# Two decoder layers on Trainium2: a six-slot weight ring, 32-column value products in the first self attention, and a new order of its array work

## The chip, the cores and the metric

The kernel runs on all 8 cores of one Trainium2 chip. Each core computes 128 of the 1024 output rows (one of 4 sequences, one of its two tiles of 128 tokens in the last layers) and talks to no other core. The metric is the device time of the slowest core in microseconds (us), the median of a few runs.

## The reference, cut to what matters

Two post-norm decoder layers over x [4, 256, 512] with a context [4, 64, 512]. After each of six sublayers stands `x = layernorm(x + f(x))`: self attention, cross attention, a mixture feed-forward, and the same three again. The change touches the first two.

```python
# L0 self attention: 32 heads of 16, one shared key/value head, causal
q = (x @ wq_w.T + wq_b).reshape(b, t, 32, 16)
k1 = x @ wk_w.T + wk_b            # [b, t, 16]
v1 = x @ wv_w.T + wv_b            # [b, t, 16]
weights = softmax(where(causal, einsum('bhqd,bkd->bhqk', q, k1) / 4, -inf))
out = einsum('bhqk,bkd->bqhd', weights, v1).reshape(b, t, 512) @ wo_w.T + wo_b
# L0 cross attention: 32 heads of 128, 8 key/value heads over 64 context keys
q, k = rmsnorm(x @ Wq.T) * q_norm_w, rmsnorm(ctx @ Wk.T) * k_norm_w
out = softmax(q k^T / sqrt(128) + mask) @ (ctx @ Wv.T) @ Wo.T
```

## The kernel before, in words

Each core computes its whole sequence (two tiles of 128 tokens) up to the second self attention. Projections are made at nearly float32 accuracy: every operand is split into a rounded part ("high", float32r) and a rest ("low"), and `products` (L48 to L56) issues three matmuls for one product, high by high, high by low, low by high. So an operand costs one rounding copy (ScalarE, or VectorE for some) and one subtraction (VectorE or GpSimd).

**The weight ring.** `Stream` (L69 to L187) streams all weights in batches of 1 MB (4 chunks of 128x512 float32). The raw ring has RAW = 4 slots (L74) of one batch, the ring of split halves SPLIT = 4. `load` (L113) runs on SyncE's queue in the order of `weight_batches` (L1823): batch 0 a0_q, 1 a0_o, 2 x0_q0, 3 x0_q1, 4 and 5 x0_k0, x0_k1, 6 and 7 x0_v0, x0_v1, 8 x0_o0, 9 x0_q2, 10 x0_o1, 11 x0_q3, and on. Batch b goes to slot b % RAW, so it waits until batch b - RAW is used up: a split batch by the last subtraction of its four chunks (L121, L122), a raw one by its last matmul (L125). `build` issues the inputs of the first attention, then the first RAW batches, then the late inputs (bias and x), seven constants (ctx_raw among them) and the inputs of both mixtures, then the rest (L1917 to L1931).

**L0 self attention** (`l0_self_attention`, L290 to L666). Per group c of 8 heads (four groups) the queries are made (`query`, 12 matmuls into bank XB), rounded by ScalarE (`query_high`, L404), the rest made by VectorE (`query_low`, L408), spread by selection matrices into a stacked layout (`stack`, two parts, L576) and copied out (`stack_out`, L417). A group has UN = 6 units: two for the first 128 queries (4 heads by 128 keys) and four for the second (2 heads by 256 keys), each 128x512 numbers; UB = 24 units in all. One unit goes through all engines:

- TensorE `scores(u)` (L605, L608) into SB[u % 3];
- VectorE `maxima(u)` (L484); ScalarE the exponentials with their sums (L455), 4 of 128 columns or 2 of 256; VectorE the reciprocals (L515); GpSimd the scaling of a_pb (L387);
- TensorE `transpose(u)` (L617), four blocks into TB[u % 2]; ScalarE copies the block out as the high part a_pth (L445) and VectorE subtracts for the low part a_ptl (L519);
- TensorE `attend(u)` (L620): all 128 columns of the stationary values are filled (vdh, vdl: the 16 value columns repeated in four strips), three matmuls of 512 columns, or six of 256, into OB.

Every engine runs its own written-out loop over steps u, and its queue is strictly in order. At step u TensorE issues scores(u), transpose(u - 4), attend(u - 6), and a query or a stack at u % 6 = 1, 3, 5 (L637 to L659). ScalarE: the copy of unit u - 5, the exponentials of u, a query_high at u % 6 = 1, a stack_out at 4 and 5. VectorE: reciprocals u - 1, a_ptl of u - 5, maxima u + 1. When a group's outputs are complete, ScalarE and VectorE take them out strip by strip, 4 instructions of 32x128 each (a_oh L477, a_ol L535). Beside this, `beside` (L347) spreads the splits of a0_o and x0_q0 over steps 5 to 19 (VectorE L152, GpSimd L164). The output projection is `project` (L547): chunks 0 to 2 of token tile 0 at step 24, of tile 1 at step 26, the last chunk of tile 0 at step 28, and the last of tile 1 in `finish` (L661). The last thing ScalarE and GpSimd do in this stage is the split of x0_q1 (L479, L397).

**Into L0 cross attention** (`l0_cross_attention`, L686). TensorE (L807 to L820): the context keys `context(pe, 0)` (L741, 16 matmuls of 512 columns from raw weights, the halves of a bank's rows, bank 3), `before.finish`, the context values `context(pe, 1)` (bank 4), the transposes of the normed rows of both tiles (L239), then the first query product. ScalarE: x_ksq (L890), x_vn (L892), then xT_high (L246). GpSimd: krs (L996), then the inverse roots n_rs of the norm (L232). VectorE: `boundary` (L268), that is y + acc of tile 0, its moments, normalise, the same of tile 1, with the low parts between. Then eight groups of 4 heads follow, in which `values` (L797) uses matmuls with a 64-column stationary operand, and scores(0) and values(0) use banks 3, 4 and 5.

Of the kernel before, what the change touches and what calls it, by code (L numbers as in the profile page):

```python
# [22 lines left out]
P = 128  # L23
# [16 lines left out]
Programs = namedtuple("Programs", "sync gpsimd scalar vector tensor output finish begun",  # L40
                      defaults=(None, None))
# [27 lines left out]
class Stream:  # L69
# [4 lines left out]
    CHUNKS, RAW, SPLIT = 4, 4, 4  # L74
# [215 lines left out]
def l0_self_attention(own, k, a):  # L290
# [21 lines left out]
    STRIPS = 4  # L312
    v_rows = sb("v_rows", [P, NT, STRIPS * HD0])
    vdh, vdl = sb("vdh", [P, 2, 2, P], R), sb("vdl", [P, 2, 2, P], R)
# [8 lines left out]
    pth, ptl = sb("pth", [P, 2, 4, P], R), sb("ptl", [P, 2, 4, P], R)  # L323
# [3 lines left out]
    STRIP = 2 * HD0  # L327
# [3 lines left out]
    def strips(t, odd):  # L331
        return t[:, :, odd].rearrange("p k (s r) -> p k s r", r=STRIP)[:, :, :, odd * HD0:(odd + 1) * HD0]

    values = v_rows[:].rearrange("p k (s r) -> p k s r", r=HD0)

    def strip_parts(qt, c):
        for i in range(STRIPS):
            rows = slice(i * STRIP, (i + 1) * STRIP)
            yield OB[qt][rows, i * P:(i + 1) * P], rows, slice(qt * P, (qt + 1) * P)

    m = semaphores(k, "a0", "cst cst2 kv_in x_in0 x_in1 kv_hi kv_lo x_hi x_lo kv_made kv_done kf_hi kd_done "
                   "vt_ready vt_out cst_split zeroed picks vd_hi vd_lo q_ready q_hi q_lo st_ready st_out s_ready "
                   "max_done exp_done inv_done p_done t_ready t_hi t_lo o_ready o_hi o_lo y_ready y_done bias_done")
# [27 lines left out]
    def gpsimd(pool):  # L371
        for t in (kd, pick_h, pick_l, vdh, vdl):
            last = nc.gpsimd.memset(f32(t[:]), 0.0)
# [45 lines left out]

    def scalar(act):  # L420
        act.wait_ge(m.kv_in, 16)
        nc.scalar.activation(kvh[:], kvraw, ACT.Copy).then_inc(m.kv_hi, 1)
        for kts, arrived in zip(halves(), x_in):
# [10 lines left out]
        stack_out(act, 0, 0)  # L434
        act.wait_ge(m.vt_ready, 1)
        nc.scalar.activation(v_rows[:], OB[0][:, 0:NT * P].rearrange("p (t n) -> p t n", t=NT)[:, :, STACK:],
                             ACT.Copy).then_inc(m.vt_out, 1)
        stack_out(act, 0, 1)
        for u in range(UB + 8):
            if 5 <= u < UB + 5:  # L440
                i = u - 5
                act.wait_ge(m.t_ready, i + 1)
                if i >= 2:
                    act.wait_ge(m.o_ready, i - 1)
                nc.scalar.activation(pth[:, i % 2], TB[i % 2][:].rearrange("p (n q) -> p n q", q=P),  # L445
                                     ACT.Copy).then_inc(m.t_hi, 1)
# [18 lines left out]
            if u == 1:  # L465
                act.wait_ge(m.vt_out, 1)
                act.wait_ge(m.zeroed, 1)
                for odd in range(2):
                    last = nc.scalar.activation(strips(vdh, odd), values, ACT.Copy)
                last.then_inc(m.vd_hi, 1)  # L470
# [16 lines left out]
    def vector(dve):  # L487
# [22 lines left out]
        for u in range(UB + 8):  # L510
            if 1 <= u < UB + 1:
# [10 lines left out]
            if u + 1 < UB:  # L522
                maxima(dve, u + 1)
            if u < UB and u % UN == 1 and u // UN + 1 < NCH:
                query_low(dve, u // UN + 1)
            if u == 2:
# [1550 lines left out]
```

## Time and profile before

| | |
|---|---|
| median of 3 runs (lowest, highest) | 555.79 us (555.24, 568.59) |
| the profiled execution's own time | 554.44 us |
| span of its slowest core (first to last instruction) | 552.6 us |
| spans of the 8 cores | 546.1 to 552.6 us |
| TensorE, weight loads, VectorE, ScalarE, GpSimd busy | 477.2, 404.5, 288.3, 305.7, 316.3 us |

The span is that of one core; the 1.8 us between it and the execution's own time lie around it. Times in the rows below count from the span's start. Self attention of layer 0 runs to 91.6 us, the way into cross attention to about 109 us, the eight groups of cross attention to 227 us; the rest is the mixture and layer 1.

### The profile page before, as it was taken

The page shows a single profiled execution, that of the slowest core. Times are in us where ns is not written, and L with a number is a line of the kernel's source. Part 1 is how long each engine was busy: PE and PEld are TensorE (multiplying, and loading weights), DVE is VectorE, ACT ScalarE, POOL GpSimd, SP SyncE. Part 2 cuts the span into 40 slices and gives each one's busy share as a digit, 9 for nine tenths or more (in the row PEclk, how much of TensorE's full clock was granted, in tenths as well). Part 3 has the DMA queues.
Part 4 walks back from the last instruction along what each step waited for, and adds up shares of the span by engine and source line. Part 5 has one row for each costly group of instructions (what it writes and reads, how often), then busy time and mean ns, then how long its engine had stood idle before and what let it go on. Part 6 is the DMA issues. An engine that isn't in the chain of part 4 may idle for free.

```text
span 552.6 us, 8403 instructions; the slowest of 8 cores (546.1 to 552.6 us)
## 1 busy us (share of the span) xinstructions
PE 477.2 (86%) x2910; PEld 404.5 (73%) x2910; DVE 288.3 (52%) x643; ACT 305.7 (55%) x834; POOL 316.3 (57%) x282
## 2 busy tenths in 40 slices
PE   2788786699999996757999899999878999999964
PEld 1677673277777774535999799999756999999853
DVE  2378865236555556475256764645636254454533
ACT  2599973156555555132368577677641285666730
POOL 2176754026555559174059687786862076666862
PEclk9989999799999999785999999999989999999987
DMA  7951020714444445311104234324350056444100
GB/s 197 312 154 65 14 77 9 312 59 161 157 170 158 166 163 206 116 34 49 72 1 152 94 138 153 123 107 153 103 200 2 1 168 267 177 154 154 75 0 20
DMA packets 12825, 67.59 MB, mean 122 GB/s; under 512 B 2672, under 2 KB 3184, under 8 KB 5232
## 3 DMA queue, kind: packets, MB, share of 16 engines
q1 hardware_dynamic: 12784, 67.06, 34.3%
q8 instruction: 23, 0.38, 0.2%
q14 instruction: 18, 0.15, 0.1%
HBM read 66.80 MB, written 0.26 MB: 121 GB/s over the span
## 4 chain that ended last, share of the span: by engine, by line
PE 68%; DVE 11%; ACT 8%; POOL 5%; issue 4%; DMA 2%; SPq 1%; POOLq 0%; ACTq 0%; DVEq 0%
PE bank L54 44%; PE bank L1738 5%; POOL w_low L164 4%; PE bank L803 2%; PE bank L793 2%; PE bank L1760 2%; ACT a_pb L455 2%; ACT w_high L150 2%; DMA w_raw<-in_a_wq 1%; DVE a_ol L1416 1%; PE bank L832 1%; PE bank L617 1%; PE bank L264 1%; PE bank L258 1%; DMA w_raw<-in_x_wv 1%
## 5 line engine op out<-in xcount | busy, mean ns | idle before, releaser
L164 POOL TENSOR_TENSOR w_low<-w_raw,w_high 128x512 fp32r<-128x512 f32 x159 | 203.6, 1302 | 53.6 <-ACT w_high L150 53.5
L150 ACT ACTIVATE w_high<-w_raw 128x512 fp32r<-128x512 f32 x152 | 87.2, 632 | 5.3 <-DMA w_raw<-in_a_wq 5.2
L54 PE MATMUL bank<-xT_high,w_high 128*128 128x256 f32 (+1 forms) x176 | 51.4, 292 | 4.3 <-DVE w_low L167 4.2
L54 PE MATMUL bank<-xT_low,w_high 128*128 128x256 f32 (+1 forms) x176 | 50.9, 289 | 0.0
L54 PE MATMUL bank<-xT_high,w_low 128*128 128x256 f32 (+1 forms) x176 | 50.8, 289 | 0.0
L1288 POOL TENSOR_TENSOR a_pb<-a_pb,a_rinv 128x512 f32<-128x512 f32 (+1 forms) x32 | 25.8, 827 | 43.1 <-DVE a_rinv L1403 43.0
L1592 POOL TENSOR_TENSOR x_pb<-x_pb,x_rinv 128x640 f32<-128x640 f32 x16 | 20.1, 1253 | 37.5 <-DVE x_rinv L1701 37.5
L1341 ACT ACTIVATE a_pb<-bank,a_nmax 128x256 f32<-128x256 f32 x64 | 26.5, 419 | 25.8 <-DVE a_nmax L1395 24.6
L54 PEld LDWEIGHTS bank<-xT_high,w_high 128*128 128x128 f32 x176 | 34.3, 195 | 5.1 <-DVE w_low L167 4.5
L387 POOL TENSOR_TENSOR a_pb<-a_pb,a_rinv 128x512 f32<-128x512 f32 x24 | 25.0, 1040 | 20.1 <-DVE a_rinv L515 20.0
L54 PE MATMUL bank<-w_high,a_oh 128*128 128x512 f32 x72 | 30.2, 420 | 5.0 <-DVE a_ol L1417 5.0
L54 PEld LDWEIGHTS bank<-xT_low,w_high 128*128 128x128 f32 x176 | 34.3, 195 | 0.2
L54 PEld LDWEIGHTS bank<-xT_high,w_low 128*128 128x128 f32 x176 | 34.3, 195 | 0.0
L1738 PE MATMUL bank<-x_xT,w_raw 128*128 128x128 f32 x256 | 31.0, 275 | 0.0
L1738 PEld LDWEIGHTS bank<-x_xT,w_raw 128*128 128x128 f32 x256 | 30.3, 192 | 0.0
L455 ACT ACTIVATE a_pb<-bank,a_nmax 128x128 f32<-128x128 f32 (+1 forms) x64 | 26.3, 424 | 5.0 <-DVE a_nmax L484 4.6
L54 PE MATMUL bank<-w_low,a_oh 128*128 128x512 f32 x72 | 28.8, 401 | 0.0
L54 PE MATMUL bank<-w_high,a_ol 128*128 128x512 f32 x72 | 28.7, 399 | 0.0
L54 PE MATMUL bank<-w_high,xT_high 128*128 128x512 f32 (+1 forms) x68 | 28.4, 418 | 0.0
L935 DVE TENSOR_REDUCE x_qv<-x_q 128x4 f32<-128x512 f32 x16 | 10.6, 663 | 32.9 <-ACT x_q L860 32.9
L232 POOL TENSOR_TENSOR n_rs<-n_ve,minus_half 128x1 f32<-128x1 f32 x10 | 5.5, 548 | 38.1 <-DVE n_ve L214 38.1
L54 PE MATMUL bank<-w_high,xT_low 128*128 128x512 f32 (+1 forms) x68 | 26.9, 395 | 0.0
(287 smaller groups left out, 1403.3 us busy)
## 6 DMA issues: line engine op xcount, KB each, us to landing
w_raw<-in_x_wq SPq DMA_DIRECT2D x16, 1024.0 KB, 5.2
w_raw<-in_x_wo SPq DMA_DIRECT2D x16, 1024.0 KB, 5.5
w_raw<-in_a_wo SPq DMA_DIRECT2D x9, 1024.0 KB, 4.9
w_raw<-in_a_wq SPq DMA_DIRECT2D x8, 1024.0 KB, 5.2
w_raw<-in_x_wk SPq DMA_DIRECT2D x3, 1024.0 KB, 4.9
w_raw<-in_x_wv SPq DMA_DIRECT2D x3, 1024.0 KB, 4.9
w_raw<-in_f_w SPq DMA_DIRECT2D x2, 1024.0 KB, 4.8
w_raw<-in_a_wk SPq DMA_DIRECT2D x1, 1024.0 KB, 4.9
```

The source lines that it names most:

```text
L54: last = nc.tensor.matmul(out, lhsT, rhs, start=start and i == 0, stop=stop and i == len(passes) - 1, skip_group_check=cover)
L150: self.nc.scalar.activation(self.high[:, slot, c], raw, ACT.Copy).then_inc(self.m.high_act, 1)
L164: self.nc.gpsimd.tensor_tensor(self.low[:, slot, c], raw, f32(self.high[:, slot, c]), ALU.subtract).then_inc(self.m.low_pool, 1)
L387: nc.gpsimd.tensor_tensor(pv, pv, rinv[:, u % PBUF, 0:n].unsqueeze(2).to_broadcast([P, n, wd]), ALU.mult).then_inc(m.p_done, 1)
L455: last = nc.scalar.activation(pv[:, i], SB[u % 3][:, i * wd:(i + 1) * wd], ACT.Exp, bias=nmax[:, u % PBUF, i:i + 1], accum_out=rsum[:, u % ...
L793: last = nc.tensor.matmul(SB[:, at:at + CTX], qT[:, h, t * P:(t + 1) * P], kT[:, u % QUARTER, u // QUARTER], start=True, stop=True)
L803: last = nc.tensor.matmul(UB[i][half_rows(j), :], vT[:, u % QUARTER, u // QUARTER], w.raw_chunk(f"x0_o{u}", 2 * i + j), start=True, stop=True)
L1288: last = nc.gpsimd.tensor_tensor(pv, pv, rinv[:, p % 2, :, q:q + 1].to_broadcast([P, 2, S - q * P]), ALU.mult)
L1341: last = nc.scalar.activation(pb[:, p % 2, j, q, q * P:], score(j, q), ACT.Exp, bias=nmax[:, p % 2, j, q:q + 1], accum_out=rsum[:, p % 2, ...
L1592: nc.gpsimd.tensor_tensor(pb[:, p % 2], pb[:, p % 2], rinv[:, p % 2].unsqueeze(2).to_broadcast([P, 2, KEYS]), ALU.mult).then_inc(m.p_done, 1)
L1738: last = nc.tensor.matmul(QB[p % 2][:, h * P:(h + 1) * P], weights[:, kt * HD:(kt + 1) * HD], xT[:, kt], start=kt == 0, stop=kt == KT - 1)
L1760: last = nc.tensor.transpose(bank, pb[:, p % 2, j, at:at + n], k.ident[:])
```

## The change

- RAW becomes 6, so that six batches can lie in the ring, and x0_k0 and x0_k1 are loaded with the first four.
- The values of L0 self attention are kept as plain float32 in vd [128, 2, 2, 32] (32 columns: one strip for even, one for odd heads), and the transposed probabilities as plain float32 in pt. `attend` issues one matmul for each head and key tile, with a 32-column stationary operand, into the 32 rows of OB that belong to it: 4 matmuls of 128 columns in every unit. The low parts a_ptl, a_vdl and their subtractions are gone; the copy out of TB is made by ScalarE for units with u % 3 = 0 and by VectorE for the others.
- OB now holds a group's outputs as 128x128, so a_oh and a_ol are one instruction each instead of four; a_ol moves a step later.
- TensorE's loop issues scores(u + 1) at step u, queries at u % 6 = 0, stacks at 2 and 4; ScalarE's stack_out are at 3 and 5. VectorE's order becomes copy, maxima(u + 1), reciprocals(u - 1).
- The context keys are computed in the loop, half at step 20 and half at step 22, into bank 7 (the bank of the queries). The banks of the context transposes change; scores(0) of cross attention takes over the wait for vt_out from values(0).

The other lines of the diff move the allocation of the context tiles and of semaphores.

```diff
-    CHUNKS, RAW, SPLIT = 4, 4, 4
+    CHUNKS, RAW, SPLIT = 4, 6, 4
...
+    STRIP = 2 * HD0
+    STRIPS = P // STRIP
+    vd = sb("vd", [P, NT, 2, STRIP])
+    pt = sb("pt", [P, 2, 4, P])
...
+    def by_act(u):
+        return u % 3 == 0
+    def copied(pe, u):
+        on_act = sum(by_act(i) for i in range(u + 1))
+        if on_act:
+            pe.wait_ge(m.out_act, on_act)
+        if u + 1 - on_act:
+            pe.wait_ge(m.out_dve, u + 1 - on_act)
...  (scalar)
+        for odd in range(2):
+            last = nc.scalar.activation(vd[:, :, odd, odd * HD0:(odd + 1) * HD0],
+                                        OB[0][:, 0:NT * P].rearrange("p (t n) -> p t n", t=NT)[:, :, STACK:STACK + HD0],
+                                        ACT.Copy)
+        last.then_inc(m.vd_out, 1)
-            if 5 <= u < UB + 5:
+            if 5 <= u < UB + 5 and by_act(u - 5):
...
-                elif u % UN in (4, 5):
-                    stack_out(act, c, u % UN - 4)
+                elif u % UN in (3, 5):
+                    stack_out(act, c, u % UN // 4)
...
-                for bank, rows, cols_ in strip_parts(qt, c):
-                    last = nc.scalar.activation(oh[rows, c, cols_], bank, ACT.Copy)
-                last.then_inc(m.o_hi, 1)
+                nc.scalar.activation(oh[:, c, qt * P:(qt + 1) * P], OB[qt][:, 0:P], ACT.Copy).then_inc(m.o_hi, 1)
...  (vector)
+            if 5 <= u < UB + 5 and not by_act(u - 5):
+                i = u - 5
+                dve.wait_ge(m.t_ready, i + 1)
+                if i >= 2:
+                    dve.wait_ge(m.o_ready, i - 1)
+                nc.vector.tensor_copy(pt[:, i % 2], TB[i % 2][:].rearrange("p (n q) -> p n q", q=P)).then_inc(
+                    m.out_dve, 1)
+            if u + 1 < UB:
+                maxima(dve, u + 1)
             if 1 <= u < UB + 1:
...
-            if 5 <= u < UB + 5:
-                i = u - 5
-                dve.wait_ge(m.t_hi, i + 1)
-                nc.vector.tensor_tensor(ptl[:, i % 2], TB[i % 2][:].rearrange("p (n q) -> p n q", q=P),
-                                        f32(pth[:, i % 2]), ALU.subtract).then_inc(m.t_lo, 1)
...  (tensor, attend)
-                last = products(nc, out, [(vdh[:, kt, odd], vdl[:, kt, odd], pth[:, u % 2, kt::kts],
-                                           ptl[:, u % 2, kt::kts])], start=v in (0, 2) and kt == 0,
-                                stop=v in (1, UN - 1) and kt == kts - 1, cover=True)
+                for i in range(n):
+                    odd, strip = divmod(j + i, STRIPS)
+                    last = nc.tensor.matmul(OB[qt][strip * STRIP:(strip + 1) * STRIP, 0:P], vd[:, kt, odd],
+                                            pt[:, u % 2, i * kts + kt], start=odd == 0 and kt == 0,
+                                            stop=odd == 1 and kt == kts - 1, skip_group_check=True)
...  (tensor, the loop)
+        scores(0)
+        stack(0, 1)
         for u in range(UB + 6):
-            if u < UB:
-                scores(u)
-                if u == 0:
-                    stack(0, 1)
+            if u + 1 < UB:
+                scores(u + 1)
...
-                if u % UN == 1:
+                if u % UN == 0:
                     query(c)
-                elif u % UN in (3, 5):
+                elif u % UN in (2, 4):
                     stack(c, u % UN // 4)
+            if u in (UB - 4, UB - 2):
+                pe.wait_ge(m.st_out, 2 * NCH)
+                context_keys(pe, (u - UB + 4) // 2)
...  (l0_cross_attention)
-    KB, VB, KTB, VTB = k.ps[3], k.ps[4], k.ps[2], k.ps[7]
+    KB, VB, KTB, VTB = k.ps[7], k.ps[4], k.ps[2], k.ps[3]
...
+            pe.wait_ge(k.cst_in, k.CST)
...
-        context(pe, 0)
         before.finish(pe)
-        context(pe, 1)
+        context(pe, 1, range(KT))
```

## Rows read from the trace of the kernel before

**Rows 1.** The page: the chain that ended last, by engine.

```profile
PE 68%; DVE 11%; ACT 8%; POOL 5%; issue 4%; DMA 2%; SPq 1%; POOLq 0%; ACTq 0%; DVEq 0%
```

**Rows 2.** Chain of waits after the loop (start us, us, what).

```profile
87.19 0.27 ACT a_oh L477
...
89.04 4.96 POOL w_low L164 x4
...
94.02 5.86 DMA w_raw<-in_x_wv
...
100.01 5.78 PE bank L741 x16
...
108.23 0.66 PE bank L239 x4
108.89 2.80 PE bank L54 x12
```

**Rows 3.** SyncE's queue, its weight loads (start us, us, issues).

```profile
5.87 3.18 SPq L130 DMA_DIRECT2D w_raw<-in_x_wq  x2
...
70.75 23.59 SPq L130 DMA_DIRECT2D w_raw<-in_x_wv  x2
```

**Rows 4.** Busy us by stretch (x instructions), granted clock, DMA share, GB/s.

```profile
37.20:51.10 13.90, 12.24 (x89) 10.84 (x88) 10.44 (x25) 12.53 (x48) 10.06 (x10) 1.00 0.17 67
51.10:65.30 14.20, 12.42 (x89) 10.82 (x88) 11.96 (x30) 13.22 (x50) 9.94 (x10) 1.00 0.21 76
65.30:74.30 9.00, 5.37 (x41) 4.64 (x40) 7.23 (x19) 7.90 (x30) 5.88 (x6) 1.00 0.26 91
74.30:87.20 12.90, 12.43 (x79) 10.49 (x79) 7.28 (x17) 6.15 (x19) 4.44 (x3) 1.00 0.05 20
...
91.60:100.00 8.40, 0.04 (x1) 0.02 (x1) 5.06 (x11) 0.00 (x0) 4.43 (x5) 0.65 0.48 178
100.00:105.90 5.90, 5.89 (x18) 1.87 (x19) 0.00 (x0) 0.09 (x1) 0.00 (x0) 0.64 0.66 279
```

**Rows 5.** TensorE's timeline over one step: scores, transposes, values, stack.

```profile
59.56 0.29 PE L605 MATMUL bank<-a_caus,ident_r 128*128 128x256 f32 x1
...
59.98 0.63 PE L617 MATMUL bank<-ident,a_pb 128*128 128x128 f32 x4
60.37 0.37 PE L54 MATMUL bank<-a_pth,a_vdh 128*128 128x256 f32 x1
...
61.16 0.28 PE L581 MATMUL bank<-a_qh,a_pick_h 128*128 128x256 f32 x1
...
61.63 0.40 PE L605 MATMUL bank<-a_caus,ident_r 128*128 128x512 f32 x1
```

**Rows 6.** One turn's groups by line (xcount, busy us, mean ns, idle).

```profile
L519 DVE TENSOR_TENSOR a_ptl<-bank,a_pth 128x512 fp32r<-128x512 f32 x6 | 4.1, 678 | 0.1
...
L445 ACT ACTIVATE a_pth<-bank 128x512 fp32r<-128x512 f32 x6 | 3.6, 607 | 0.0
...
L535 DVE TENSOR_TENSOR a_ol<-bank,a_oh 32x128 fp32r<-32x128 f32 x8 | 2.3, 287 | 1.1 <-ACT a_oh L477 0.9
```

**Rows 7.** The chain in cross attention: eight 64-column matmuls.

```profile
121.67 1.87 PE bank L803 x8
```

**Rows 8.** Instructions of two lines: duration ns min/median/max, first and last start.

```profile
L617 PE MATMUL bank<-ident,a_pb x96: 270/272/447, 28.6 to 83.7; 128*128 128x128 f32 x96
...
L803 PEld LDWEIGHTS bank<-w_raw,x_vT x64: 132/137/137, 121.6 to 213.6; 128*64 128x64 f32 x64
L803 PE MATMUL bank<-w_raw,x_vT x64: 592/592/644, 121.6 to 214.1; 128*64 128x512 f32 x64
```

**Rows 9.** TensorE after the loop, the context keys.

```profile
87.09 3.65 PE L741 MATMUL bank<-w_raw,ctx_raw 128*64 128x512 f32 x16
```

**Rows 10.** VectorE in the norm ahead of cross attention.

```profile
95.53 0.55 DVE L218 TENSOR_SCALAR acc<-acc,n_mv,n_rs 128x512 f32<-128x512 f32 x1 [0.87 <-POOL n_rs L232]
...
97.65 0.15 DVE L214 TENSOR_SCALAR n_ve<-n_mv 128x1 f32<-128x1 f32 x1
```

More of the change, by code:

```diff
@@ L36 @@
 MASKED = -1e30
[L40 to L41 removed]
+Programs = namedtuple("Programs", "sync gpsimd scalar vector tensor output finish begun context_keys",
+                      defaults=(None, None, None))
 def f32(ap):
@@ L326, in l0_self_attention @@
     YB = (SB[0], SB[1])
-    STRIP = 2 * HD0
     HALF = KT // 2
     bias_kv, scale_kv, sign_k, low_k = (cols[:, NCH + i:NCH + i + 1] for i in range(4))
[L331 to L339, printed above, removed]
     m = semaphores(k, "a0", "cst cst2 kv_in x_in0 x_in1 kv_hi kv_lo x_hi x_lo kv_made kv_done kf_hi kd_done "
-                   "vt_ready vt_out cst_split zeroed picks vd_hi vd_lo q_ready q_hi q_lo st_ready st_out s_ready "
-                   "max_done exp_done inv_done p_done t_ready t_hi t_lo o_ready o_hi o_lo y_ready y_done bias_done")
+                   "vt_ready vd_out cst_split zeroed picks q_ready q_hi q_lo st_ready st_out s_ready "
+                   "max_done exp_done inv_done p_done t_ready out_act out_dve o_ready o_hi o_lo y_ready y_done bias_done")
     x_in = (m.x_in0, m.x_in1)
@@ L371, in gpsimd @@
     def gpsimd(pool):
-        for t in (kd, pick_h, pick_l, vdh, vdl):
+        for t in (kd, pick_h, pick_l, vd):
             last = nc.gpsimd.memset(f32(t[:]), 0.0)
@@ L515, in vector @@
                 nc.vector.reciprocal(rinv[:, i % PBUF, 0:n], rsum[:, i % PBUF, 0:n]).then_inc(m.inv_done, 1)
[L516 to L523 removed]
             if u < UB and u % UN == 1 and u // UN + 1 < NCH:
                 query_low(dve, u // UN + 1)
[L526 to L532 removed]
+            if u >= 8 and (u - 8) % UN in (1, UN - 1):
+                c, qt = (u - 8) // UN, (u - 8) % UN // 4
                 dve.wait_ge(m.o_hi, c * 2 + qt + 1)
[L534 to L536 removed]
+                tok = slice(qt * P, (qt + 1) * P)
+                nc.vector.tensor_tensor(ol[:, c, tok], OB[qt][:, 0:P], f32(oh[:, c, tok]), ALU.subtract).then_inc(
+                    m.o_lo, 1)
             if u + 2 in beside:
@@ L729, in wide, with context @@
         return ap.unsqueeze(2).to_broadcast([ap.shape[0], ap.shape[1], n])
-    def context(pe, which):
+    def context(pe, which, kts):
         bank, ready = ((KB, m.k_ready), (VB, m.v_ready))[which]
         names = [f"x0_{'kv'[which]}{i}" for i in range(HALVES)]
-        for name in names:
-            w.wait_raw(pe, name)
-        for kt in range(KT):
+        if kts[0] == 0:
+            pe.wait_ge(k.cst_in, k.CST)
+            for name in names:
+                w.wait_raw(pe, name)
+        for kt in kts:
             for i, name in enumerate(names):
@@ L742, in context, with context_keys @@
                                         stop=kt == KT - 1)
-        last.then_inc(ready, 1)
+        if kts[-1] == KT - 1:
+            last.then_inc(ready, 1)
+    def context_keys(pe, half):
+        context(pe, 0, range(half * KT // 2, (half + 1) * KT // 2))
     def context_transposes(pe, src, bank, ready):
@@ L787, in scores @@
             pe.wait_ge(m.kt_out, 1)
+            pe.wait_ge(m.vt_out, 1)
         else:
@@ L798, in values @@
         w.wait_raw(pe, f"x0_o{u}")
-        if u == 0:
-            pe.wait_ge(m.vt_out, 1)
         for i in range(PAIRS):
@@ L1883, in build @@
                 n1 = Norm(ctx, k, "n1", k.acc, NT, k.ps[0:2])
-                with ExitStack() as own:
-                    a0, n1.rows_done = l0_self_attention(own, k, a)
                 second_sems = counted(late)
@@ L1888, in build @@
                 n3 = Norm(ctx, k, "n3", k.acc, NT, (k.ps[5], k.ps[1]))
+                context_tiles = l0_context_tiles(early, nc)
+                k.sems, k.taken = early, first_sems
+                with ExitStack() as own:
+                    a0, n1.rows_done = l0_self_attention(own, k, a)
+                k.sems, k.taken = late, second_sems
                 with ExitStack() as own:
```

41 lines of the change are left out of this document (9 added, 32 removed).

## The prediction, made before the changed kernel was run

> **What bounds the kernel now.** I read the chain that ended last first: TensorE holds 68% of it [rows 1]. Then I followed it in order of time. In the eight groups of cross attention and in layer 1 it is TensorE at work. Two stretches differ, and the change touches both: the self attention loop of layer 0, and the way from it into cross attention.
>
> The way into cross attention: call T the end of the last value product (87.2 us, where a_oh begins) and Q the start of the first query product of cross attention after both tiles are normed (108.9). Between them lie 21.7 us [rows 2]. ScalarE takes out a_oh, then rounds x0_q1; GpSimd subtracts its four chunks (4.96 us, to 94.0); only then is slot 3 free, so that x0_v1 can be loaded (5.86 us, to 99.9), and the context values wait for it. SyncE's queue says the same: the two loads of x_wv were issued 23.6 us apart from 70.75 on [rows 3]. TensorE was busy for 0.04 us of 8.4 [rows 4], and its clock was then down: 16 context matmuls took 5.78 us at a granted clock of 0.64, against 3.65 us for the same 16 right behind the loop [rows 2, 4, 9]. That is the lower of its two levels, 1.2 GHz, for most of the stretch.
>
> The loop: steps 8 to 19 are two turns of 13.9 and 14.2 us. In the second ScalarE is busy 13.2, TensorE 12.4, VectorE 12.0 and GpSimd 9.9 us [rows 4]. No engine is full; each in turn waits for the next, ScalarE is nearest to full. Steps 20 to 22 with the last scores take 9.0 us with TensorE busy 5.4, and the rest to T 12.9 us with TensorE busy 12.4 [rows 4]: there TensorE is the bound.
>
> **The ring.** Six slots let x0_v0 and x0_v1 wait for a0_q and a0_o, which are used up in the first half of the loop, so the load at 94.0 leaves the path. Two more MB lie in the first loads. They are issued behind the four batches there and ahead of the bias, x, the constants and the mixture's inputs. Two issues at that place took 3.2 us [rows 3], and x0_v0's wait for a0_q comes later than these; the first of the displaced data (x, bias, ctx_raw) is used at step 20 or later. Nothing waits, 0; at worst the 2 MB share bandwidth with the first chunks. Later loads run further ahead; no wait of a compute engine for a later load stands in the chain, so 0 there too.
>
> **The way into cross attention, worked out.** From T: a_oh is one instruction of 0.27 instead of four (1.1), so the subtractions that began 1.85 after T begin at T + 1.0 and end at T + 6.0. In the trace the first tile's normalising starts 1.53 after their end (95.53 after 94.00 [rows 2, 10]): T + 7.5, done 8.05. VectorE needs 2.27 from that start to the second tile's moments (97.80 [rows 10]): T + 9.8. Meanwhile TensorE has done `finish` (0.27 and 0.29 for the last a_oh and a_ol, three matmuls of 0.23, and the gaps: 1.5) and the context values (3.65 [rows 9]), to T + 5.2, then waits for the norm; transposes (0.66) and rounding (0.6) of tile 0 end at about T + 9.4. Then low part 0.69, normalise 0.55, transposes 0.66 [rows 2]: Q at T + 11.8, instead of 21.7. Saved 9.9. TensorE is now idle from T + 5.2 to 8.1 and nearly so to 11.1. Before, 8.4 us of idling was followed by the low level; the 12 query matmuls take 2.8 us at the high one and would take 2.8 more. I take 1.0 of it, between 0 and 2.8: 8.9 saved. What is late next is GpSimd's x0_q1, ahead of the norm's roots. The moved wait for vt_out (scores(0)) is met by a copy that ScalarE makes ahead of the query's; behind it on TensorE would queue the values; 0.
>
> **The loop, engine by engine, for a turn of six units.** ScalarE: 13.2, less four of six copies (0.5 each from start to start, 0.607 long [rows 6]), less three of four a_oh parts twice (0.27 each [rows 2], 1.6): 9.6. VectorE: 12.0, six subtractions of 0.6 (0.678 long) become four copies, taken at the same price, and six a_ol parts of 0.29 go: 9.0 [rows 6]. GpSimd: 9.9, untouched [rows 4]. It now is fuller than both.
>
> TensorE, start to start [rows 5]: scores 0.42 for a unit of 256 keys (0.47 taken for one of 128 keys, with one matmul more), transposes 0.39, values 0.79, a stack of four matmuls 0.47, so 1.42 for the twelve of a query. So a turn was 4 x 0.42 + 2 x 0.47 + 6 x 0.39 + 6 x 0.79 + 0.94 + 1.42 = 12.1. The value products become A. The nearest rows for a narrow stationary operand are the 64-column ones: eight matmuls of 592 ns each went through in 1.87 us, that is two at a time [rows 7, 8]. Four 128-column transposes start about 0.1 apart and last 0.27 each [rows 5, 8], so some 0.165 of a duration is pipeline and a 512-column one occupies 0.43: four pairs are 1.71 and 0.16 is what stands between them and the next form; going in costs about 0.1. With four at a time A is 0.11 + 0.25 = 0.36; with them one behind another as the transposes are, 0.44 + 0.25 = 0.69; I take 0.5. Then a turn is 7.3 + 6 x 0.5 = 10.3, GpSimd 9.9, ScalarE 9.6. Scores a unit ahead let maxima and exponentials start while TensorE still transposes, so waits shrink; I add 0.5: 10.8, or 1.8 a step (before: 2.34). The copies by VectorE now stand ahead of maxima in its queue and wait for the transposes a step back; behind them wait ScalarE's exponentials; with TensorE up to two units ahead this is covered.
>
> Sum: steps 8 to 19: 28.1 becomes 12 x 1.8 = 21.6. Steps 20, 21 and scores(23): TensorE 3 x 0.42 + 2 x 0.39 + 2 x 0.5 + 1.9 for the first half of the context keys = 4.9, with waits 5.2. From there to T TensorE has six transposes 2.3, eight value products 4.0, the second half of the keys 1.9, projections 4.9 (21 matmuls of 512 columns at 0.23, as 12 take 2.80 [rows 2]): 13.1, with waits 13.4. Together 40.2 against 28.1 + 9.0 + 12.9 = 50.0: saved 9.8. The context keys cost 3.8 of these but were 3.65 behind T. The waits added with them (for the constants, and for the query bank's last copy at step 17) are met long before; behind them transposes would queue. By A = 0.36 with GpSimd as the bound (1.65 a step) the loop saves 13.5; by A = 0.69 (1.95) 6.0. Steps 0 to 7 I leave as they are, within 1 either way.
>
> The Trainium skill (TensorEngine Tiling (Array Packing), Tiling Modes) says that switching between tiling modes drains the engine, which speaks against 24 short groups in another mode; the same page (Overview) promises up to four times for 32 columns. The trace agrees with the drain at 0.16 us [rows 7]. With the page's four at a time the loop would save the 13.5 above, without any overlap it is the rivals below.
>
> **Total.** 9.8 + 8.9 = 18.7 us, of the execution's own 554.4 (span 552.6 and 1.8 around it) 535.7. The median of the runs is 1.4 above that execution: 537.0 us. Cross attention and the rest shift as a whole: TensorE is in the chain throughout the eight groups.
>
> **The rivals.**
> - *Only the slot's wait goes.* The loop's pace is one of waits between in-order queues, not of work: it stays at 2.34 a step. For it: before, no engine was over 93% busy. Against: two of the edits shorten ScalarE, the fullest. Saved 8.9 alone: about 547. Chance 0.14.
> - *More goes.* A = 0.36, GpSimd the bound, the clock stays up, steps 0 to 7 shorter by 2: 13.5 + 9.9 + 2 = 25: 530.5 or less. Against: four engines within 15% of each other wait for each other. Chance 0.10.
> - *No overlap of the narrow matmuls.* Each starts when the one before has ended, 0.27 as a transpose lasts [rows 8]: A = 4 x 0.27 + 0.25 = 1.34, a turn 15.3, 30.6 + 6.6 + 19.8 = 57.0 instead of 50.0. Less 8.9: 554. Against: [rows 7]. Chance 0.05.
> - *Slower.* The same place, where the load of each narrow operand is not hidden either (0.14 each, the nearest load's length [rows 8]): A = 4 x 0.41 + 0.25 = 1.9, turn 18.7: 37.4 + 7.7 + 24.3 = 69.4, 19.4 more, less 8.9: 566. The loop and its end take 27.5 + 22 A, so it decides from A = 1.42 on. Against: the eight 64-column loads of 0.137 lay inside the 1.87. Chance 0.04.
>
> **How the numbers follow.** The forecast, 530.5 to 545, has 0.67; 537.0 is its time. The range of 8 in 10 reaches up over the rival with only the slot and down over half of "more goes": 528 to 549. A measurement of this kernel tells about 2% (11.1 us) from no change, so faster needs under 544.7: 0.67 less its edge, 0.10, and a little of the first rival: 0.80. Within 2%: most of the first rival, the third and the edge: 0.16. Slower: 0.04.
>
> **What would show it.** Right: no TensorE wait for x_wv; x0_v1 issued before step 20; the context values at about 3.7 us; T near 77 and Q about 12 after it; a turn near 10.8 with TensorE and GpSimd over 90%; the four value matmuls of a unit taking 0.4 to 0.7 from the last transpose to the next scores; L164 and n_rs in the chain ahead of Q. Wrong: value products above 0.8 a unit; a turn still near 14 with idle engines; the low clock level in the loop; a start of the loop later than 19.9 (then the two MB in front cost); cross attention's groups longer than 13.5 us.

## The result, and the profile of the changed kernel

The changed kernel takes 540.3 us as a median (539.7 to 540.8), the kernel before in the same session 556.1; the ratio is 0.9715 with an interval of 0.9699 to 0.9730. 537.0 was forecast, with a range of 528 to 549. The profiled execution took 540.6 us, its span is 538.8.

The chain that ended last by engine (the page of the changed kernel), to be held against [rows 1]:

```profile
PE 69%; DVE 11%; ACT 7%; POOL 6%; issue 4%; DMA 2%; SPq 1%; POOLq 0%; ACTq 0%; DVEq 0%
```

The shares are almost the same; the change only shows by stretch. Windows of the changed kernel (stretch, then busy us and instructions of each engine, granted clock, DMA share, GB/s): two turns, the loop's end, and the way into cross attention, against [rows 4].

```profile
35.91:47.73 11.82, 11.53 (x111) 8.86 (x107) 10.00 (x23) 9.71 (x39) 10.07 (x10) 1.00 0.69 172
47.73:59.57 11.84, 11.54 (x111) 8.86 (x107) 10.01 (x24) 9.74 (x40) 10.20 (x10) 1.00 0.25 91
69.36:80.55 11.19, 11.12 (x97) 7.70 (x97) 3.23 (x7) 1.04 (x4) 3.54 (x3) 1.00 0.04 14
80.55:92.63 12.08, 6.75 (x28) 3.38 (x29) 7.09 (x15) 4.03 (x8) 7.01 (x7) 0.82 0.33 105
```

A turn of six units takes 11.8 us instead of 13.9 and 14.2. TensorE is busy 98% of it, where it had 88%; no other engine is over 87%. So the loop is now bound by one engine. 10.8 was forecast.

SyncE's queue in the changed kernel (start us, us, issues): both loads of x_wv are now issued within 14.5 us from 36.37 on, in the middle of the loop, not at 94.0 [rows 3].

```profile
36.37 14.50 SPq L130 DMA_DIRECT2D w_raw<-in_x_wv  x2
```

The chain of waits of the changed kernel from T on (start us, us, what), against [rows 2]:

```profile
80.55 0.28 ACT a_oh L475
80.83 0.53 ACT w_high L150
...
81.42 4.97 POOL w_low L164 x4
86.40 0.98 POOL x_krs L997
87.38 0.52 POOL n_rs L232
87.93 0.56 DVE acc L218
88.53 1.13 PE bank L239 x4
...
92.63 3.93 PE bank L54 x12
```

No transfer stands in it any more. GpSimd's four subtractions for x0_q1 lie ahead of the norm's root, as the prediction had it, and Q comes 12.1 us after T (11.8 forecast). The twelve query products then took 3.93 us instead of 2.80. The granted clock says why (windows of the changed kernel): TensorE was busy 1.8 of 4 us from 84 to 88, and then the granted clock is 0.52 from 88 to 92 and 0.63 from 92 to 96, so mostly its lower level of 1.2 GHz.

```profile
84.00:88.00 4.00, 1.81 (x10) 0.36 (x6) 2.85 (x7) 0.60 (x1) 3.89 (x4) 1.00 0.00 0
88.00:92.00 4.00, 1.60 (x7) 1.21 (x8) 3.25 (x7) 0.60 (x1) 0.54 (x1) 0.52 0.84 268
92.00:96.00 4.00, 4.00 (x14) 3.24 (x14) 1.29 (x2) 0.60 (x1) 0.00 (x0) 0.63 0.91 258
```

One core is a thin basis for terms of one or two us: the start of the first scores scatters over the cores from 15.2 to 19.9 us before and from 17.9 to 20.6 after. So I took four marks on each of the eight cores and averaged: S (first scores), T (the first a_oh instruction after the last value product; where a_oh has four parts, the last part's start less 0.84), Q, and the end of the first twelve query products. The same for every kernel of the study, with its ratio to the kernel before. (Of order_back the cores 0 to 3 are taken, since in its profile the other die ran at a lower clock.)

| kernel | S | S to T | T to Q | 12 products | rest | ratio (interval) |
|---|---|---|---|---|---|---|
| before | 18.0 | 66.3 | 21.4 | 3.2 | 440.8 | 1 |
| changed | 19.0 | 59.7 | 11.7 | 4.8 | 441.4 | 0.9715 (0.9699 to 0.9730) |
| ring_five | 18.5 | 67.1 | 12.4 | 4.3 | 440.8 | 0.9853 (0.9818 to 0.9888) |
| ring_four | 18.5 | 59.3 | 20.5 | 3.2 | 440.7 | 0.9863 (0.9828 to 0.9898) |
| order_back | 18.4 | 64.1 | 11.7 | 4.5 | 441.1 | 0.9784 (0.9751 to 0.9818) |
| values_twice | 18.8 | 67.4 | 11.7 | 4.3 | 441.6 | 0.9862 (0.9831 to 0.9893) |
| wide_early | 18.4 | 66.9 | 10.8 | 3.1 | 441.2 | 0.9816 (0.9789 to 0.9843) |
| keys_after | 18.3 | 55.9 | 12.4 | 4.0 | 441.5 | 0.9653 (0.9631 to 0.9674) |
| split_early | 18.5 | 59.0 | 8.2 | 3.6 | 441.6 | 0.9627 (0.9594 to 0.9660) |
| pairs_early | 18.0 | 55.5 | 8.2 | 3.2 | 441.7 | 0.9561 (0.9532 to 0.9590) |
| threes_early | 18.4 | 56.0 | 8.2 | 4.0 | 440.6 | 0.9594 (0.9572 to 0.9615) |
| pairs_keys | 18.6 | 53.0 | 9.8 | 2.9 | 442.8 | 0.9572 (0.9544 to 0.9600) |

By this table the loop gave 6.6 us (1.1 from the scores of unit 0 to those of unit 8, 4.6 from there to those of unit 20, 1.0 from there to T), the way into cross attention 9.7, and 1.6 came back as the low clock in the query products, 1.0 at the start and 0.6 in the rest: 13.1 for the mean of the cores; 13.8 between the slowest cores of the two profiles, 15.8 between the medians of the runs. Below, a ratio is turned into us with 556.

### The profile page after: what moved, and what is told of

Read it like the earlier page. It is cut to its first block, busy times and chain, and to the rows that moved or that the text cites. A ratio compares the mean times of both kernels' runs of the same rounds, so it can differ in the third digit from the quotient of the medians.

```text
span 538.8 us, 8486 instructions; the slowest of 8 cores (534.3 to 538.8 us)
## 1 busy us (share of the span) xinstructions
PE 474.8 (88%) x2982; PEld 395.9 (73%) x2982; DVE 278.4 (52%) x609; ACT 290.0 (54%) x793; POOL 315.8 (59%) x281
## 4 chain that ended last, share of the span: by engine, by line
PE 69%; DVE 11%; ACT 7%; POOL 6%; issue 4%; DMA 2%; SPq 1%; POOLq 0%; ACTq 0%; DVEq 0%
PE bank L54 44%; PE bank L1739 5%; POOL w_low L164 4%; PE bank L805 2%; PE bank L797 2%; ACT w_high L150 2%; PE bank L1761 2%; DMA w_raw<-in_a_wq 2%; DVE a_ol L1417 1%; PE bank L239 1%; PE bank L833 1%; PE bank L625 1%; PE bank L258 1%; PE bank L264 1%; PE bank L610 1%
## 5 line engine op out<-in xcount | busy, mean ns | idle before, releaser
L376 POOL TENSOR_TENSOR a_pb<-a_pb,a_rinv 128x512 f32<-128x512 f32 x24 | 25.4, 1066 | 14.1 <-DVE a_rinv L521 13.9
L246 ACT ACTIVATE xT_high<-bank 128x512 fp32r<-128x512 f32 x9 | 5.4, 598 | 42.3 <-PE bank L239 42.3
## 6 DMA issues: line engine op xcount, KB each, us to landing
w_raw<-in_x_wk SPq DMA_DIRECT2D x3, 1024.0 KB, 18.6
```

The costliest lines, as they stand in the source:

```text
L376: nc.gpsimd.tensor_tensor(pv, pv, rinv[:, u % PBUF, 0:n].unsqueeze(2).to_broadcast([P, n, wd]), ALU.mult).then_inc(m.p_done, 1)
```

## The experiments

**The ring by itself, from both sides.** ring_five is the kernel before with one edit, ring_four the changed kernel with one.

```diff
-    CHUNKS, RAW, SPLIT = 4, 4, 4
+    CHUNKS, RAW, SPLIT = 4, 5, 4      (ring_five, in the kernel before)
-    CHUNKS, RAW, SPLIT = 4, 6, 4
+    CHUNKS, RAW, SPLIT = 4, 4, 4      (ring_four, in the changed kernel)
```

> The kernel before with a ring of five slots instead of four and nothing else (six don't fit beside its four-strip buffers); x0_v1 then waits for x0_q0, which is used up in the loop, instead of x0_q1. Theory: the slot's wait is a part of its own, whatever the loop does. T (start of a_oh) stays at about 87, TensorE waits nowhere for x_wv, Q comes 12.7 after T (11.8 forecast for one a_oh, 0.8 more for four parts, 12.1 measured in the changed kernel), so 8 to 9.5 us less than the kernel before: 547. Rival: the end of the loop or the norm hides part of it; Q - T stays above 15 and less than 6 us are saved.

> The changed kernel with the ring back at four slots and nothing else. Theory: the slot's wait stands by itself. From the first scores to T stays at the changed kernel's 57.6 to 60.3, TensorE waits for x_wv again, Q - T goes from 11.7 to 20 (before: 20.5 with four parts of a_oh, one is 0.8 less): 8 us more, 548. In it is also what the two MB in front cost: if they delay the first scores (mean of the cores 19.0 against 18.0 before), these come back to about 18 here, and only 7 are lost. Rival: with the loop 8 us shorter x0_q1 is late too, its own load or x0_v1's now collides with others, and Q - T is above 22.

Both came out as the theory had it: ring_five took 8.2 us off the kernel before with its loop untouched (67.1 against 66.3), ring_four gave 8.2 us back with the changed loop untouched (59.3 against 59.7). The ring and the loop simply add: 8.2 for the ring, 7.6 for the rest (ring_four against the kernel before), 15.8 together. The chain of ring_four (core 0) shows the old wait again, and that the context values pay for the idling, at 5.45 us instead of 3.6, so that the query products behind them are at full pace:

```profile
79.91 4.97 POOL w_low L164 x4
...
84.90 6.55 DMA w_raw<-in_x_wv
...
91.59 5.45 PE bank L739 x16
...
100.14 2.80 PE bank L54 x12
```

With the ring mended this low stretch doesn't vanish; it moves onto the query products (3.2 to 4.8 us in the mean). Whether the two MB in front cost something at the start stays open: S is 18.0 to 18.6 with four or five slots and 18.3 to 19.0 with six, inside its scatter over the cores.

**The order of TensorE's array.** order_back undoes it, with the places of ScalarE's stack_out that belong to it, and keeps the rest, VectorE's new order too.

```diff
-        scores(0)
-        stack(0, 1)
         for u in range(UB + 6):
-            if u + 1 < UB:
-                scores(u + 1)
+            if u < UB:
+                scores(u)
+                if u == 0:
+                    stack(0, 1)
...
-                if u % UN == 0:
+                if u % UN == 1:
                     query(c)
-                elif u % UN in (2, 4):
+                elif u % UN in (3, 5):
                     stack(c, u % UN // 4)
...  (scalar)
-                elif u % UN in (3, 5):
-                    stack_out(act, c, u % UN // 4)
+                elif u % UN in (4, 5):
+                    stack_out(act, c, u % UN - 4)
```

> The changed kernel with the old order of TensorE's array in the loop (scores in their own step, query at 1, stacks at 3 and 5, ScalarE's copies at 4 and 5); narrow value products, ring and context keys stay as changed. Theory A: the loop of before lost its time to waits between the in-order queues (14.2 us a turn with 12.1 of TensorE work), and the new order took them away: a turn of 13 us or more with TensorE under 92% busy, 2.5 to 5 us more in all (543 to 546). Theory B: what ScalarE lost (four parts of a_oh, four of six copies) took them away, and the order does nothing: a turn stays at 11.8 and the time within 1 us of the changed kernel's 540.3.

Theory A holds: 3.8 us more, and the loop 4.4 longer. A window over one turn (order_back, core 3, columns as above), and TensorE's waits from 36 to 60 us (who waited for whom: us, times, longest):

```profile
38.17:51.61 13.44, 12.04 (x108) 8.84 (x107) 9.59 (x21) 9.89 (x39) 10.93 (x10) 1.00 0.53 158
```

```profile
PE bank L610 <- DVE a_pt L513: 2.4, 4, 0.9
PE bank L625 <- DVE a_ol L528: 1.1, 1, 1.1
```

The turn is 13.44 us with the same products in it, and TensorE waits for the transposed probabilities' copies and for a_ol. In the changed kernel (core 3) the same view has another wait alone, and a short one:

```profile
PE bank L598 <- ACT a_qs L406: 0.6, 2, 0.3
```

**What the narrow products cost.** values_twice issues each of them twice (so that the output of the attention comes out doubled), with as many changes of form as in the changed kernel. A change of form is here the going over from matmuls in full tiles to the 32-column ones and back.

```diff
+            for again in range(2):
                 for kt in range(kts):
                     for i in range(n):
...
```

> The changed kernel with each value product of the self attention of layer 0 issued twice into the same bank (the attention's values come out doubled); the number of changes of form on TensorE stays. Theory A: the narrow products themselves are cheap and the change of form around them is what a unit pays. Then a unit grows by 0.2 us where its four products use four strips and by 0.4 where they use two strips twice: six units 2.0 a turn, 8 us in all with the end of the loop (548). Theory B: the products cost what stands between them and the next scores, 0.36 and 0.56: 3.0 a turn and 12 us in all (552).

8.2 us more, theory A; the turn measured on core 1 is 13.63, so 1.8 longer, against 2.0 expected, and TensorE is busy all of it. The chain of values_twice shows the two kinds of unit (x16 records are eight matmuls, since a plain float32 matmul leaves two):

```profile
63.70 0.57 PE bank L626 x16
...
65.26 1.00 PE bank L626 x16
```

In the changed kernel the same units take 0.36 and 0.56:

```profile
60.62 0.36 PE bank L625 x8
...
61.97 0.56 PE bank L625 x8
```

So four narrow matmuls cost 0.21 us where they go to four strips and 0.44 where they use two strips twice, and 0.12 to 0.15 of each unit is the change of form. wide_early has the same products in full 128-column tiles. It is to be held against split_early (below), whose edit it contains; it also has five ring slots for six, a stationary operand filled up with zeros, and the read-outs a_oh and a_ol in four parts.

```diff
-                for i in range(n):
-                    odd, strip = divmod(j + i, STRIPS)
-                    last = nc.tensor.matmul(OB[qt][strip * STRIP:(strip + 1) * STRIP, 0:P], vd[:, kt, odd],
-                                            pt[:, u % 2, i * kts + kt], ...)
+                last = nc.tensor.matmul(out, vd[:, kt, odd], pt[:, u % 2, kt::kts], ...)
```

> As split_early, with value products in full 128-column tiles: the same plain float32 products, a stationary operand of 128 columns in which each head's 16 value columns stand and the rest are zero, two matmuls of 256 columns a unit or one of 512, and a_oh and a_ol in four parts again; five ring slots. No change of form at all. Theory A: on TensorE these products cost 0.43 us a unit (two passes of 256 columns twice), against 0.76 for the narrow ones with all that the change of form brings: the end of the loop gets 2 us shorter, while the turns stay near 11.8 as VectorE and ScalarE get the parts back (VectorE 10.0 + 1.7, ScalarE 9.7 + 1.6): 533 to 537 in all. Theory B: the narrow form is what made the products cheap: they now cost 0.8 a unit and the loop is as long as before, 544.

Theory A fell: 545.1 us, 10.5 more than split_early, as theory B said. The chain of wide_early:

```profile
47.66 0.86 PE bank L637 x2
...
68.63 0.44 PE bank L622 x4
69.07 0.87 PE bank L637 x4
```

One float32 matmul of 512 columns takes 0.86 us, two of 256 take 0.87, twice what I had put down. Against it the 0.21 of four strips is a quarter and the 0.44 of two strips a half: narrow tiles on different strips do run side by side, four or two at a time. The Trainium skill (TensorEngine Tiling (Array Packing), Overview) promises up to four times for 32 columns; these rows agree. TensorE's own work is what made wide_early slow: 12.8 of a turn of 13.25 us, and its waits from 36 to 60 us are 0.8 in all. VectorE is back at 11.0 and ScalarE at 10.7, with a_oh and a_ol in four instructions again, but neither bounds the turn:

```profile
36.53:49.78 13.25, 12.78 (x80) 10.66 (x79) 11.01 (x24) 10.72 (x43) 9.89 (x10) 1.00 0.27 81
```

**The context keys.** keys_after takes them out of the loop and puts both halves ahead of the context values.

```diff
-            if u in (UB - 4, UB - 2):
-                pe.wait_ge(m.st_out, 2 * NCH)
-                context_keys(pe, (u - UB + 4) // 2)
...
     def finish(pe):
+        pe.wait_ge(m.st_out, 2 * NCH)
+        keys_in[0](pe, 0)
+        keys_in[0](pe, 1)
         project(pe, 1, [NCH - 1])
```

> The changed kernel with both halves of the context keys taken out of the loop and put behind it, in front of the last projection's end and the context values. Theory A: in the loop, where TensorE is 99% busy, they cost their whole 3.7 us, and behind T they fill the 4.6 us in which TensorE waits for the norm: T comes 3.7 earlier, Q - T grows by about 1.0 only, the first query products keep their clock more often: 2.7 to 4 us less than the changed kernel (537). Theory B (the change's reason for moving them): they were on the path before and come back there whole: T 3.7 earlier, Q - T 3.7 longer, time as the changed kernel's 540.

Theory A: 3.4 us less. The loop got 3.8 shorter, T to Q grew by 0.7, the query products gave 0.8 back. So moving the keys into the loop, a part of the change, cost this much: the end of the loop is full on TensorE (11.12 of 11.19 us) and the place behind it is not. The wait there is a new one, though (chain of keys_after, core 6): the keys' squares and sums stand ahead of the tiles' sums in VectorE's queue.

```profile
75.97 3.61 PE bank L742 x16
...
79.60 0.61 ACT x_ksq L894
...
80.24 0.70 DVE x_kss L950
...
81.81 0.69 DVE acc L538
```

**GpSimd's x0_q1 ahead of the norm.** split_early makes this split in steps 20 to 23.

```diff
+            if UB - 4 <= u < UB:
+                w.split_high(act, "x0_q1", u - UB + 4)      (in ScalarE's loop)
+            if UB - 4 <= u < UB:
+                w.split_low(pool, "x0_q1", u - UB + 4)      (in GpSimd's loop)
```

> The changed kernel with the split of x0_q1 (ScalarE's four roundings, GpSimd's four subtractions) moved from behind the loop into its steps 20 to 23. Theory A: GpSimd's 4.97 us for x0_q1 ahead of the roots of the norm is what is late between T and Q. Then n_rs of the first tile comes some 4 to 5 us earlier, TensorE goes from the context values (done 5.3 after T) to the norm's transposes with little idling, Q - T falls from 12.1 to about 8.5, the first query product keeps its clock (2.8 instead of 3.9), and 3.5 to 4.7 us are saved: 536. Theory B: the extra roundings hold up ScalarE's last exponentials, T comes as much later and nothing is won.

Theory A: 4.9 us less, T to Q 8.2, T no later. The chain of split_early (core 0) has no GpSimd, TensorE waits 2.4 us between the context values and the norm's transposes, and the products run at full pace; on four of the eight cores they still took 1.4 to 1.6 us more, so their mean is 3.6:

```profile
80.22 3.61 PE bank L743 x16
...
86.25 0.66 PE bank L239 x4
86.91 2.80 PE bank L54 x12
```

**Fewer changes of form.** pairs_early is split_early with two units' products together; threes_early with three. The larger pt leaves room for five ring slots only.

```diff
-    CHUNKS, RAW, SPLIT = 4, 6, 4
+    CHUNKS, RAW, SPLIT = 4, 5, 4
...
-    pt = sb("pt", [P, 2, 4, P])
+    pt = sb("pt", [P, 4, 4, P])
...
-            if u >= 6:
+            if u >= 7 and u % 2:
+                attend(u - 7)
                 attend(u - 6)
```

> As split_early, with the value products of two units issued together every second step (four buffers for the turned probabilities, five ring slots to make room for them): the same products, half as many changes of form. Theory A: what a unit's value products cost on TensorE beyond 0.2 or 0.4 us is the change of form, 0.3 with the longer transpose and the longer first scores around it. Twelve changes less save 2.5 to 3.6 us on the TensorE-bound loop: first scores to T 56.5 instead of 59.7, time 533. Theory B: the change of form costs nothing, only the products do: time as split_early's 536.5, or more, as the exponentials of two units bunch.

> As pairs_early, with the value products of three units together every third step and six buffers for the turned probabilities: 8 changes of form instead of 12 (24 in the changed kernel). From split_early to pairs_early the turn went from 11.83 to 10.75, 0.36 for each of three changes less. Theory A: the price of a change goes on counting: a turn of 10.75 - 0.36 = 10.4, the loop 1.5 us shorter than with pairs, 529. Theory B: at 10.75 the turn is already one of GpSimd and VectorE (10.5 to 11.5 busy of 12 us), and three units at once make the stops longer: loop and time as with pairs or longer, 530.6 to 533.

Pairs took 3.7 us off split_early, the turn fell to 10.74, and the loop by 3.5. But the reason I gave is half of it. The chain of pairs_early:

```profile
57.52 0.57 PE bank L629 x16
...
61.93 0.59 PE bank L629 x16
```

Two units of two strips each cost 0.59 together, not 2 x 0.56: the second unit's heads lie on the other two strips, so its matmuls run beside those of the first. Of a turn's 3.0 us of products 1.2 go (0.15 at one pair, 0.53 at two). The 0.15 is one change of form within the group, as above, so three of them make 0.45, and the other 0.76 is this overlap, which theory A didn't have.

The neighbours of a group gain as well. TensorE's timeline (pairs_early, core 0) has four transposes ahead of a group of value products, and four with none behind them:

```profile
41.85 0.63 PE L614 MATMUL bank<-ident,a_pb 128*128 128x128 f32 x4
42.41 0.66 PE L629 MATMUL bank<-a_pt,a_vd 128*32 128x128 f32 x16
...
44.46 0.60 PE L614 MATMUL bank<-ident,a_pb 128*128 128x128 f32 x4
44.82 0.37 PE L54 MATMUL bank<-xT_high,w_high 128*128 128x256 f32 x1
```

From the first transpose to the next matmul it is 0.56 in one case and 0.36 in the other. So TensorE's work fell further than the turn did, from 11.5 us (changed kernel) to 9.9, and the turn of 10.74 is no longer TensorE's: it waits 0.8 us for ScalarE's a_qs, and GpSimd is busy 10.25.

```profile
35.57:46.31 10.74, 9.91 (x108) 8.18 (x107) 9.51 (x21) 9.60 (x40) 10.25 (x10) 1.00 0.41 147
```

With three units the strips no longer pair up: the chain of threes_early has

```profile
65.71 1.00 PE bank L629 x24
```

so 2.0 a turn instead of 1.75. The turn stayed all the same: from the scores of unit 8 to those of unit 14 it is 10.8 in the mean of the cores in both kernels, and from unit 20 to T 19.1. So theory A's 10.4 fell, as theory B had it, since the turn isn't TensorE's. threes_early came out 1.8 us above pairs_early, but their intervals overlap; in the table it is behind by 0.8 in the twelve query products (the low clock), 0.5 in the loop's first eight steps and 0.4 at the start, and ahead by 1.1 in the rest.

**Keys into the remaining idle time.** pairs_keys is pairs_early with the context keys behind `finish`, in this order on TensorE: keys, first tile's transposes, values, second tile's transposes; and the keys' sums, root and product behind the tiles' on VectorE and GpSimd.

> As pairs_early, with the context keys behind the loop, the first tile's transposes between keys and values, and VectorE's, ScalarE's and GpSimd's steps for the keys moved behind those for the norm. In split_early TensorE waits 2.4 us between the context values and the first query product. Theory A: the keys, 3.7 us of a TensorE-bound loop's end, fill these waits and the first one for the moments: T comes 3.7 earlier, Q - T is 10.4 instead of 8.15: 1.4 us less, 529.2. Theory B: the keys' own chain (squares, sums, root, product) is now late for the products of the second tile, and Q to the end of these grows by over 1 us: no gain, 531.

Nothing was gained: the ratio is 0.9572 against 0.9561, no difference that can be told. Theory A took the loop's end for TensorE's alone, but GpSimd stands close behind: from 57 to 75 us TensorE is busy 17.7 us in pairs_early (core 3) and GpSimd 16.6. Without the keys T came not 3.7 but 1.6 us earlier (from the scores of unit 20, 17.5 for 19.1). TensorE now waits for the scaled probabilities a_pb, and GpSimd, which makes them, is busy all the time (pairs_keys, core 3: the stretch, and one of TensorE's waits from 52 to 78 us; the 1.3 stands on every core):

```profile
57.00:75.00 18.00, 15.91 (x167) 11.60 (x166) 9.08 (x23) 10.53 (x42) 18.00 (x16) 1.00 0.15 60
```

```profile
PE bank L614 <- POOL a_pb L376: 1.3, 2, 1.0
```

Behind T, Q comes 1.6 later (9.8 for 8.2), which takes it all back. The other 0.9 of the 2.5 by which the loop is shorter isn't the edit's, which changes nothing so early: six of the eight cores took the shorter of two lengths in the first eight steps (last section) where two did in pairs_early, which is 1.0 in the mean. The twelve query products took 2.9 on all eight cores, so nothing is left of the low clock there. But the rest is 1.1 longer, and the granted clock says where: not in the groups of cross attention (83.2 us in both from the second tile's first query product to the eighth group's), but from the start of the mixture (the first matmul of L258) to layer 1's first exponentials, 63.2 us for 62.1 in the mean. Core 7, pairs_early, then pairs_keys:

```profile
205.92:267.95 62.03, 52.24 (x335) 46.33 (x336) 31.07 (x73) 26.10 (x74) 28.16 (x26) 0.86 0.06 18
205.21:268.93 63.72, 53.93 (x335) 47.61 (x336) 31.06 (x73) 26.07 (x74) 28.15 (x26) 0.84 0.06 17
```

The same matmuls take 1.7 us more at the lower mean clock. In pairs_keys seven of the eight cores are like this, in pairs_early one. Why isn't shown.

The best version is pairs_early: 530.6 us, 4.4% under the kernel before and 1.6% under the changed one.

## Why the prediction came out as it did

- *The ring and the way into cross attention.* Right in mechanism and size: no wait for x_wv, x0_v1 issued in the loop, T to Q 11.7 in the mean for 11.8, GpSimd's x0_q1 as what is late next (split_early shows it). ring_five and ring_four show that the part is independent of the loop, so the first rival's 8.9 was a true part of the sum (8.2 measured twice).
- *The low clock* behind the idling was put at 1.0 of 0 to 2.8, a value chosen between the two and not worked out; it was 1.1 on the profiled core and 1.6 in the mean.
- *The start.* The two MB in front were put at nothing; S is 1.0 later in the mean, inside its scatter. Steps 0 to 7 were left as they were; from the scores of unit 0 to those of unit 8 the mean of the cores became 1.1 shorter.
- *The value products, A = 0.5.* From the first product to the next matmul a unit takes (0.36 x 2 + 0.56 x 4) / 6 = 0.49, but that it is the forecast number is luck. A was 0.25 for four products (between 0.11 and 0.44, by the pace of the transposes, 0.11 apart) and 0.25 for the change of form on both sides. A plain float32 product of 128 columns costs twice a transpose (0.86 / 4 = 0.215 in a full tile), and the products alone take 0.36 (0.21 or 0.44), so the 0.49 holds only 0.13 of the change. The reading of [rows 7, 8] that 64-column matmuls go two at a time holds, though what I counted there as eight matmuls were four with two records each: in full tiles four of 512 columns would take 4 x 0.86 = 3.4 us, and they took 1.87.
- *The step that missed* is "a turn is 7.3 + 6 x 0.5 = 10.3", and in it the 0.5: both of its terms were too small. The larger part of the change of form is paid by the neighbours. TensorE's timeline in the changed kernel over one unit, against [rows 5]:

```profile
41.14 0.60 PE L610 MATMUL bank<-ident,a_pb 128*128 128x128 f32 x4
41.66 0.63 PE L625 MATMUL bank<-a_pt,a_vd 128*32 128x128 f32 x8
42.23 0.39 PE L598 MATMUL bank<-a_caus,ident_r 128*128 128x256 f32 x1
42.45 0.40 PE L601 MATMUL bank<-a_kd,a_qs 128*128 128x512 f32 x1
```

  From the first transpose to the first value product it is 0.52 (0.39 before), and from the matmul behind the values to the next 0.22 (0.12 before); over the groups of all eight cores the medians are 0.53 for 0.38, and 0.22 for 0.12. So the change costs 0.13 + 0.13 + 0.10 = 0.36 where 0.25 was taken, and A is 0.36 + 0.36 = 0.72: 7.3 + 6 x 0.72 = 11.6, against 11.5 measured busy and 11.8 with 0.3 of waiting. In wide_early, where no tile is narrow, it is 0.44 from the first transpose to the first product, so some 0.05 of the first 0.13 comes with plain float32 and not with the form. pairs_early shows the same price within one kernel (0.36 and 0.56 above). The same term missed at the end of the loop: steps 20 to T took 19.6 (60.91 to 80.55) for 18.6.
- *Where the loop's gain came from.* I took it from TensorE's work (12.1 to 10.3) and from waits alike. The work fell less (12.2 and 12.4 busy to 11.5); the waits fell more, from 1.7 and 1.8 to 0.3 a turn. Order and narrow tiles were both needed: with the new order but full tiles (wide_early) the loop takes 66.9, with narrow tiles but the old order (order_back) 64.1, with both 59.7. What the read-outs in one instruction, the copies taken off ScalarE and VectorE's new order gave by themselves wasn't run. The first rival (a pace of waits between in-order queues) was right about what bound the loop and wrong that it would stay so.
- *The context keys* were priced right in the loop (3.8) and as a saving of 3.65 behind T. The second half was wrong: there they are mostly hidden, and keys_after is 3.4 faster.

The sum missed by more than the total shows. On the profiled cores the loop gave 7.4 of 9.8 (two turns 2.1 short, the end 1.0 short, the first steps 0.7 better), and the execution took 540.6 for 535.7, 4.9 too long. Of this the forecast of the median shows 3.3, because 1.4 had been added for the median over the profiled execution, and the changed kernel's median is 0.3 under it. In the mean of the cores the loop gave 6.6, 3.2 too little, and the low clock, the start and the rest took another 2.2.

## What to carry to other kernels

Before packing narrow matmuls into the array, count the groups and what stands on either side of each: with 24 groups the change of form, 0.36 us each, was as dear as the products themselves, and against the split products of before TensorE won only some 0.8 of 12.3 us a turn; most of a turn's profit came from queues that no longer wait. Group narrow products so that successive ones fall on different strips; a group of two strips runs at half the gain. And once an engine is full in a loop, work moved into it costs its whole length, so look for the idle place first: here it lay right behind the loop. It doesn't stay there: in pairs_keys, with GpSimd full at the loop's end, the same move gained nothing.

## What the runs showed of the hardware that I had not expected

- A plain float32 matmul of 512 columns takes 0.86 us in a full tile and leaves two records; on four strips of 32 columns the same work took 0.21, on two 0.44 (chains of wide_early and values_twice).
- Products on other strips overlap even when they belong to another unit issued later: sixteen records in 0.59 (pairs_early).
- A group of 32-column products lengthens what stands around it: four transposes ahead of it 0.53 instead of 0.38, the first matmul behind it 0.22 instead of 0.12 (medians over all cores of the changed kernel and the one before).
- A stretch with TensorE mostly idle was followed by the lower clock level whichever work came next: the context values in ring_four (5.45 instead of 3.6), the query products in the changed kernel (3.93 instead of 2.80). With no such stretch, in pairs_keys, all eight cores ran the products in 2.9.
- From the scores of unit 0 to those of unit 8 a core takes one of two lengths in the changed kernel and its variants: 14.4 us on one core and 16.4 to 17.2 on the others in the changed kernel, 13.9 and 15.8 to 16.6 in pairs_early and pairs_keys. (In the kernel before and ring_five they scatter from 15.9 to 19.3.) What decides wasn't found, and it is one reason for means over cores.
